# Where the causal mask is added: on TensorE, or on VectorE together with the row maximum

## The chip, the cores and the metric

The kernel runs on one core of a Trainium2 chip. Five engines work side by side, each through its own queue in order: PE (TensorE, matrix products, with PEld for its weight loads), DVE (VectorE), ACT (ScalarE), POOL (GpSimd) and SP (SyncE, which here only issues DMAs). They wait for each other by semaphores. The metric is the device time of one execution in microseconds (us); the median of the runs of the kernel before is 595.66 us (three runs, 595.35 to 595.66).

## The reference

The kernel computes one layer: a layer norm, latent attention with 32 heads, a gate from a linear layer with low-rank experts, and a residual. The change touches only the attention's masked softmax.

```python
B, S, D = 2, 512, 512            # batches, positions, width; 32 heads
q = rms_norm(x @ wq_a.T, q_norm_w) @ wq_b.T          # then rotary on 64 of 192 columns
kv = x @ wkv_a.T                                     # 64 latent columns, 64 rotary ones
k_nope, v = split(rms_norm(kv_c, kv_norm_w) @ wkv_b.T)
scores = (q_nope . k_nope + q_pe . k_pe) * scale     # per head, 512 x 512
scores = where(tril, scores, finfo.min)              # the causal mask
probs = softmax(scores)
out = (probs . v) @ wo.T
x = x + out * silu(base + lora)
```

## The kernel before

Keys and values stay in their latent form, so a head's query is multiplied into that space first. A *unit* is one head of one batch: 512 queries against up to 512 keys. A unit has four *steps* (`qt` 0 to 3), one for each block of 128 queries; a block sees only the keys up to its own, so its scores are 128, 256, 384 or 512 wide (`w`). There are 64 units, 256 steps `n`.

For each step, these stand in a row:

- PE, `scores` (L473): three products with operands split in a high and a low part (L482, written qh·kTh, qh·kTl, ql·kTh in the rows), summed in a PSUM bank `sBank[n % 2]`; then a fourth product (L484) of an identity (`identb`) and a triangle of -1e37 (`mask`), both bf16 and 128 wide, which adds the causal mask to the last block. It tells `s_S`.
- DVE, `row_max` (L1028): waits for `s_S`, reduces the bank to the negated row maximum `nmax` (L1031) and tells `s_max`.
- ACT, `exps` (L648): waits for `s_max`, reads the bank, takes the exponential with `nmax` as bias into `Pr[n % 4]` in SBUF (f32), and sums the row beside it (L653; a second, short record reads that sum). It tells `s_exp`.
- PE, `transposes` (L486): waits for `s_exp` and transposes the blocks of `Pr` (L491).
- ACT `high_probs` (L662) and DVE `low_probs` (L1038) split the transposed block into two f16 parts.
- PE, `times_latents` (L494): multiplies them with the latents (L504), 3 products for each block of keys.

The order on each engine is written out by hand. In step `n`, PE makes `transposes(n)`, `scores(n + 2)`, then the step's *filler*, then `times_latents(n - 2)`. DVE makes `row_max(n + 2)`, then drains the filler of the step before, then `low_probs(n)`. So between the scores of a step and its transposes PE has about one and a half steps of other work. Fillers are given by `fillers` (L72) from the step's place `s` in a turn of 32 steps: `query` for a later unit (L403, 5 products) in 8 places, `out_project` (L431, 6 products) in 8, `out_transposes` (L420) in 4, `absorb` (L388) in 2, `merge` (L412) in 2, and none in the other 8 (0, 1, 4, 9, 23, 25, 28 and 31). Where no filler stands, L504 follows the scores.

A query on its way to the scores of its unit: PE writes it to a bank, ACT copies it (L626), SP swaps rotary pairs by DMA, POOL works three instructions on it (L764, L765, L767), ACT rounds it (`high_query`, L646) and POOL makes the low part (L790), which `scores` awaits at a unit's first step.

Eight turns of 32 steps make the program. The first and the last are written out; the six between are a loop (`Fori`) on PE, DVE, ACT, POOL, and five of them one on SP, in which the counts that a wait looks for come from a register (`W`, L107). Ahead of the first turn stand norms and projections (to about 60 us), behind the last the remaining output products, the gate and the stores.

Of the kernel before, what the change touches and what calls it, by code (L numbers as in the profile page):

```python
# [26 lines left out]
bf16 = mybir.dt.bfloat16  # L27
u32 = mybir.dt.uint32
ALU = mybir.AluOpType
ACT = mybir.ActivationFunctionType  # L30
AX = mybir.AxisListType

P = 128
B, S, D = 2, 512, 512
# [9 lines left out]
HP = 2  # L44
NP = NH // HP
GP = 2
NI = NP // GP
UPI = GP * B * HP
NU = NI * UPI
SPI = UPI * NQ  # L50
# [6 lines left out]
MASKED = -1e37  # L57
GV = 2
NB = 4
CONSTS = 9  # L60


wQ = 0
# [43 lines left out]
def W(it, value, rate):  # L107


    return value if isinstance(it, int) else it * rate + (value - rate)  # L110


def attention_kernel(nc, x, w1, wb, lbt, wp, qw, kvw, bb, cosq, sinq, cosk, sink, identd, maskd, identbd,
                     iotad, out):
    ctx = ExitStack()
    with ctx:
        def sb(name, shape, dt=f32):
            return ctx.enter_context(nc.sbuf_tensor(name, shape, dt))
# [5 lines left out]
        sBank, tBank, oBank, rBank = bank[0:2], bank[2:4], bank[4:6], bank[6:8]  # L124


        ident = sb("ident", [P, P])
        identb = sb("identb", [P, P], bf16)
        mask = sb("mask", [P, P], bf16)
        CQ = sb("CQ", [P, S])  # L130
        SQ = sb("SQ", [P, S])
        CK = sb("CK", [P, NQ, ROPE])
# [6 lines left out]
        iota = sb("iota", [P, NE])  # L139
        lbT = sb("lbT", [P, D])  # L140
# [23 lines left out]
        nmax = sb("nmax", [P, 8])  # L164
        sums = sb("sums", [P, 4, NQ * HP])
# [87 lines left out]
        def _(sp):  # L253
# [21 lines left out]

            sp.wait_ge(s_w1l, 2)
            load(0, 0, 0, 0)
            for dst, src in ((CQ, cosq), (SQ, sinq), (identb, identbd), (mask, maskd), (iota, iotad), (lbT, lbt)):
                sp.dma_start(dst[:], src).then_inc(s_const, 16)
            sp.dma_start(bbb[:, :], bb.partition_broadcast(P)).then_inc(s_const, 16)  # L280
            for h in range(HP):
# [49 lines left out]
        def _(pe):  # L331
# [141 lines left out]
            def scores(it, n):  # L473
                u, qt = unit_of(n), n % NQ
                b = (u // 2) % 2
                if qt == 0:
                    pe.wait_ge(s_ql, W(it, u + 1, UPI))

                w = (qt + 1) * P
                dst = sBank[n % 2]  # L480
                for m, (a, k) in enumerate(((qh, kTh), (qh, kTl), (ql, kTh))):
                    pe.matmul(dst[:, 0:w], a[u % 4][:, qt * P:(qt + 1) * P], k[:, b * S:b * S + w],  # L482
                              start=(m == 0), stop=False)
                pe.matmul(dst[:, w - P:w], identb[:, :], mask[:, :], start=False, stop=True).then_inc(s_S, 1)  # L484

            def transposes(it, n):  # L486
                pe.wait_ge(s_exp, W(it, n + 1, SPI))
# [84 lines left out]
        def _(act):  # L572
# [75 lines left out]
            def exps(it, n):  # L648
                u, qt = unit_of(n), n % NQ
                w = (qt + 1) * P  # L650
                act.wait_ge(s_max, W(it, n + 1, SPI))

                act.activation(Pr[n % 4][:, 0:w], sBank[n % 2][:, 0:w], ACT.Exp, bias=nmax[:, n % 8:n % 8 + 1],  # L653
                               scale=1.0, accum_out=sums[:, (u // 2) % 4, qt * HP + u % 2:qt * HP + u % 2 + 1])\
                   .then_inc(s_exp, 1)

            def high_probs(it, n):
# [200 lines left out]
        def _(dve):  # L858
# [169 lines left out]
            def row_max(it, n):  # L1028
                w = (n % NQ + 1) * P
                dve.wait_ge(s_S, W(it, n + 1, SPI))  # L1030
                dve.tensor_reduce(nmax[:, n % 8:n % 8 + 1], sBank[n % 2][:, 0:w], AX.X, ALU.max, negate=True)\  # L1031
                   .then_inc(s_max, 1)

            def low_probs(it, n):
                w = (n % NQ + 1) * P
# [14 lines left out]
            def step(it, k, s):  # L1050
                n = SPI * k + s
                if n + 2 < NN:
                    row_max(it, n + 2)
                for item in fillers(k, s - 1) if s else ():
                    drain(it, item)
                low_probs(it, n)
                if s % 8 == 3 and n > 8:
                    normalise_block(it, OPI * k + s // 8 - 1)
# [6 lines left out]
            for s in range(SPI):  # L1065
                step(0, 0, s)
                if s >= SPI - NT:

                    dve.memset(acc[:, s - SPI + NT, :], 0.0).then_inc(s_acc0, 1)
            with dve.Fori(1, NI - 1) as i:  # L1070
                for s in range(SPI):
                    step(i, 1, s)
            for s in range(SPI):
                step(NI - 1, NI - 1, s)
            normalise_block(0, NO - 1)
# [32 lines left out]
def _tables():  # L1108

    import numpy as np  # L1110
    freqs = (1.0 / 10000.0 ** (np.arange(0, ROPE, 2, dtype=np.float32) / np.float32(ROPE))).astype(np.float32)
    ang = np.outer(np.arange(S, dtype=np.float32), freqs).astype(np.float32)
    cos, sin = np.cos(ang).astype(np.float32), np.sin(ang).astype(np.float32)
    c2 = np.repeat(cos, 2, axis=1)
    s2 = np.stack([-sin, sin], axis=-1).reshape(S, ROPE)
    scale = np.float32(float(NOPE + ROPE) ** -0.5)
    cosq = np.concatenate([np.ones((KL, S), np.float32), c2.T], axis=0)
    sinq = np.concatenate([np.zeros((KL, S), np.float32), s2.T], axis=0)
    cosk = (c2 * scale).reshape(NQ, P, ROPE).transpose(1, 0, 2)
    sink = (s2 * scale).reshape(NQ, P, ROPE).transpose(1, 0, 2)  # L1120
    mask = np.triu(np.full((P, P), MASKED, np.float32), 1)
    return cosq, sinq, cosk, sink, np.eye(P, dtype=np.float32), mask, np.tile(np.arange(NE, dtype=np.float32), (P, 1))


# [38 lines left out]
```

## Time and profile before

| | before |
|---|---|
| median of the runs | 595.66 us |
| span of the profiled execution, first to last instruction | 593.6 us |
| PE busy / weight loads | 561.3 us / 442.1 us |
| DVE busy | 398.3 us |
| ACT busy | 381.8 us |
| POOL busy | 370.1 us |

The span leaves out 2.06 us of the median, which lie around the first and the last instruction. A PE that shows as busy is not a PE at its peak, since the ends of products are modelled and overlap; what a product costs is read from the starts: from one start to the next. The granted clock of TensorE is 0.990 of full speed over the span.

### The profile page before, as it was taken

Reading aid. Unit: us, or ns where it says so; the run is one execution under the profiler, and the core shown is the slowest. Engines: PE = TensorE matmul, PEld = TensorE weight load, DVE = VectorE, ACT = ScalarE, POOL = GpSimd, SP = SyncE. Lnnn points to the kernel's source line nnn. Section 1 sums busy time; section 2 is a strip of 40 time slices with the busy share of each in tenths; the row PEclk is TensorE's granted clock in tenths of the full one; section 3 lists DMA queues with packets and bytes.
Section 4 is the critical chain, followed back from the end, with each engine's and each line's share of the span. In section 5 each row is a group of like instructions: output and inputs, shape, how many; then the busy total and the mean of one; then the engine's idle time right before and its main releaser. Section 6 shows DMA issues by size and latency. Waiting matters only on the chain.

```text
span 593.6 us, 14460 instructions
## 1 busy us (share of the span) xinstructions
PE 561.3 (95%) x4880; PEld 442.1 (74%) x4880; DVE 398.3 (67%) x899; ACT 381.8 (64%) x1050; POOL 370.1 (62%) x317
## 2 busy tenths in 40 slices
PE   4888999999999999999999999999999999999854
PEld 4766777777777878787777877787878777877643
DVE  5987674487566766676567666766676657766777
ACT  3534564478567866787578757876687658856650
POOL 0546475367647774777657765785668657874365
PEclk9998999999999999999999999999999999999997
DMA  8530020032102310131013100320023001200043
GB/s 287 157 112 1 9 50 10 10 89 62 47 20 58 90 49 11 46 106 49 9 49 97 49 18 20 111 64 18 9 90 78 27 18 57 59 19 19 1 144 141
DMA packets 16156, 35.00 MB, mean 59 GB/s; under 512 B 3648, under 2 KB 4160, under 8 KB 16000
## 3 DMA queue, kind: packets, MB, share of 16 engines
q1 hardware_dynamic: 15696, 33.64, 19.5%
q10 hardware_dynamic: 432, 1.00, 0.4%
q8 instruction: 16, 0.26, 0.2%
q14 instruction: 12, 0.10, 0.0%
HBM read 24.53 MB, written 2.10 MB: 45 GB/s over the span
## 4 chain that ended last, share of the span: by engine, by line
PE 85%; DVE 10%; issue 2%; ACT 2%; DMA 1%; SPq 0%; ACTq 0%; DVEq 0%
PE bank L482 20%; PE bank L431 15%; PE bank L403 13%; PE bank L491 13%; PE bank L504 9%; PE bank L447 3%; PE bank L484 3%; PE bank L412 3%; PE bank L388 2%; PE bank L420 2%; PE bank L352 1%; PE bank L468 1%; DVE nmax L1031 1%; DMA xin<-in_x 1%; DVE xn L877 1%
## 5 line engine op out<-in xcount | busy, mean ns | idle before, releaser
L1031 DVE TENSOR_REDUCE nmax<-bank 128x1 f32<-128x128 f32 (+3 forms) x256 | 124.8, 488 | 145.1 <-PE bank L484 144.4
L653 ACT ACTIVATE probs<-bank,nmax 128x128 f32<-128x128 f32 (+3 forms) x256 | 135.4, 529 | 102.8 <-DVE nmax L1031 102.5
L790 POOL TENSOR_TENSOR ql<-q,qh 128x512 fp32r<-128x512 f32 x64 | 82.4, 1288 | 154.3 <-ACT qh L646 154.2
L662 ACT ACTIVATE probsTh<-bank 128x128 f16<-128x128 f32 (+3 forms) x256 | 110.6, 432 | 44.9 <-PE bank L491 44.7
L1038 DVE SCALAR_TENSOR_TENSOR probsTl<-bank,probsTh 128x128 f16<-128x128 f32 (+3 forms) x256 | 123.8, 484 | 9.4 <-ACT probsTh L662 8.3
L491 PE MATMUL bank<-ident,probs 128*128 128x128 f32 x640 | 120.4, 286 | 4.2 <-DVE probsTl L1038 2.2
L482 PE MATMUL bank<-kTh,qh 128*128 128x128 f32 (+3 forms) x256 | 100.9, 394 | 0.0
L504 PEld LDWEIGHTS bank<-ch,probsTh 128*128 128x128 f16 x640 | 59.7, 99 | 46.9 <-issue 33.4
L764 POOL TENSOR_TENSOR q<-q,CQ 64x512 f32<-64x512 f32 x61 | 78.1, 1281 | 9.9 <-DMA qs<-q 2.7
L504 PE MATMUL bank<-ch,probsTh 128*128 128x64 f16 x640 | 84.3, 195 | 0.0
L504 PE MATMUL bank<-ch,probsTl 128*128 128x64 f16 x640 | 83.0, 193 | 0.0
L504 PE MATMUL bank<-cl,probsTh 128*128 128x64 f16 x640 | 83.0, 193 | 0.0
L482 PE MATMUL bank<-kTl,qh 128*128 128x128 f32 (+3 forms) x256 | 82.7, 323 | 0.0
L482 PE MATMUL bank<-kTh,ql 128*128 128x128 f32 (+3 forms) x256 | 82.5, 322 | 0.0
L767 POOL TENSOR_TENSOR q<-q,qs 64x512 f32<-64x512 f32 x61 | 78.2, 1281 | 4.8
L765 POOL TENSOR_TENSOR qs<-qs,SQ 64x512 f32<-64x512 f32 x61 | 78.5, 1286 | 0.0
L491 PEld LDWEIGHTS bank<-ident,probs 128*128 128x128 f32 x640 | 69.1, 141 | 6.1 <-ACT probs L653 2.5
L403 PE MATMUL bank<-R,QWh 128*128 128x512 f32 x192 | 70.8, 423 | 1.7 <-DVE R L920 1.7
L504 PEld LDWEIGHTS bank<-cl,probsTh 128*128 128x128 f16 x640 | 58.8, 98 | 3.1 <-issue 2.7
L431 PE MATMUL bank<-Mh,OTh 128*128 128x512 f32 x128 | 55.9, 437 | 4.0 <-DVE OTl L940 4.0
L484 PE MATMUL bank<-mask,identb 128*128 128x128 bf16 x256 | 58.8, 230 | 0.0
L504 PEld LDWEIGHTS bank<-ch,probsTl 128*128 128x128 f16 x640 | 58.7, 98 | 0.0
(136 smaller groups left out, 1142.7 us busy)
## 6 DMA issues: line engine op xcount, KB each, us to landing
Wbuf<-in_wp SPq DMA_DIRECT2D x16, 576.0 KB, 3.9
qs<-q SPq DMA_DIRECT2D x122, 64.0 KB, 2.0
Wbuf<-in_wp SPq DMA_DIRECT2D x16, 448.0 KB, 3.5
xin<-in_x SPq DMA_DIRECT2D x8, 256.0 KB, 4.9
Wbuf<-in_x SPq DMA_DIRECT2D x1, 2048.0 KB, 9.8
out<-acc SPq DMA_DIRECT2D x8, 256.0 KB, 2.0
Wbuf<-in_wb SPq DMA_DIRECT2D x1, 1024.0 KB, 8.4
Wbuf<-in_w ACTq DMA_DIRECT2D x2, 456.0 KB, 5.4
```

Of the source, the lines that this page charges most:

```text
L403: mm = pe.matmul(dst[:, :], w[:, c, h, :], r[:, cols], start=(n == 0), stop=(n == 4))
L431: mm = pe.matmul(dst[:, :], (OTh, OTl)[a][:, j, t * P:(t + 1) * P], (Mh, Ml)[b][:, j, :], start=(n == 0), stop=(n == 3 * GP - 1))
L482: pe.matmul(dst[:, 0:w], a[u % 4][:, qt * P:(qt + 1) * P], k[:, b * S:b * S + w], start=(m == 0), stop=False)
L491: mm = pe.transpose(tBank[n % 2][:, k * P:(k + 1) * P], Pr[n % 4][:, k * P:(k + 1) * P], ident[:, :])
L504: mm = pe.matmul(dst, a[n % 4][:, k * P:(k + 1) * P], c[:, b * NQ + k, :], start=(m == 0), stop=(m == last))
L653: act.activation(Pr[n % 4][:, 0:w], sBank[n % 2][:, 0:w], ACT.Exp, bias=nmax[:, n % 8:n % 8 + 1], scale=1.0, accum_out=sums[:, (u // 2) % ...
L662: act.activation(Ph[n % 4][:, 0:w], tBank[n % 2][:, 0:w], ACT.Copy, scale=PS).then_inc(s_ph, 1)
L765: pool.tensor_tensor(qs[i][KL:P, :], qs[i][KL:P, :], SQ[KL:P, :], ALU.mult).then_inc(s_qv, 1)
L767: pool.tensor_tensor(q32[i][KL:P, :], q32[i][KL:P, :], qs[i][KL:P, :], ALU.add).then_inc(s_qa, 1)
L790: pool.tensor_tensor(ql[u % 4][:, :], q32[u % 2][:, :], qh[u % 4][:, :].bitcast(f32), ALU.subtract)\
L1031: dve.tensor_reduce(nmax[:, n % 8:n % 8 + 1], sBank[n % 2][:, 0:w], AX.X, ALU.max, negate=True)\
L1038: dve.scalar_tensor_tensor(out=Pl[n % 4][:, 0:w], in0=tBank[n % 2][:, 0:w], scalar=PS, in1=Ph[n % 4][:, 0:w], op0=ALU.mult, op1=ALU.subtra ...
```

## The change

The fourth product of `scores` goes, and with it `identb`. The mask becomes 128 x 512 with zeros in all but its last 128 columns, so that its last `w` columns fit any step. `row_max` becomes one `tensor_tensor_reduce`: it adds the mask's columns to the bank, scales by -1, writes the result in f32 to `Pr[n % 4]`, and folds a minimum into `nmax`, which is the negated row maximum as before. The exponential reads `Pr` and writes it in place, with scale -1. `scores(n + 2)` now awaits `s_max` of step `n`, since DVE is the bank's only reader; `row_max(n)` awaits `s_T` of step `n - 4`, since it writes the buffer which those transposes read. On DVE the six turns of the loop are written out, with constants in the waits.

```diff
-        identb = sb("identb", [P, P], bf16)
-        mask = sb("mask", [P, P], bf16)
+        mask = sb("mask", [P, S], bf16)
...
                 dst = sBank[n % 2]
+                if n >= 2:
+                    pe.wait_ge(s_max, W(it, n - 1, SPI))
                 for m, (a, k) in enumerate(((qh, kTh), (qh, kTl), (ql, kTh))):
-                    pe.matmul(dst[:, 0:w], a[u % 4][:, qt * P:(qt + 1) * P], k[:, b * S:b * S + w],
-                              start=(m == 0), stop=False)
-                pe.matmul(dst[:, w - P:w], identb[:, :], mask[:, :], start=False, stop=True).then_inc(s_S, 1)
+                    mm = pe.matmul(dst[:, 0:w], a[u % 4][:, qt * P:(qt + 1) * P], k[:, b * S:b * S + w],
+                                   start=(m == 0), stop=(m == 2))
+                mm.then_inc(s_S, 1)
...
-                act.activation(Pr[n % 4][:, 0:w], sBank[n % 2][:, 0:w], ACT.Exp, bias=nmax[:, n % 8:n % 8 + 1],
-                               scale=1.0, accum_out=sums[:, (u // 2) % 4, qt * HP + u % 2:qt * HP + u % 2 + 1])\
+                act.activation(Pr[n % 4][:, 0:w], Pr[n % 4][:, 0:w], ACT.Exp, bias=nmax[:, n % 8:n % 8 + 1],
+                               scale=-1.0, accum_out=sums[:, (u // 2) % 4, qt * HP + u % 2:qt * HP + u % 2 + 1])\
...
                 dve.wait_ge(s_S, W(it, n + 1, SPI))
-                dve.tensor_reduce(nmax[:, n % 8:n % 8 + 1], sBank[n % 2][:, 0:w], AX.X, ALU.max, negate=True)\
-                   .then_inc(s_max, 1)
+                if n >= 4:
+                    dve.wait_ge(s_T, W(it, n - 3, SPI))
+                dve.tensor_tensor_reduce(Pr[n % 4][:, 0:w], sBank[n % 2][:, 0:w], mask[:, S - w:S], -1.0, 3e38,
+                                         ALU.add, ALU.min, nmax[:, n % 8:n % 8 + 1]).then_inc(s_max, 1)
...
-            with dve.Fori(1, NI - 1) as i:
+            for k in range(1, NI - 1):
                 for s in range(SPI):
-                    step(i, 1, s)
+                    step(k, k, s)
...
-    mask = np.triu(np.full((P, P), MASKED, np.float32), 1)
+    mask = np.triu(np.full((P, S), MASKED, np.float32), S - P + 1)
```

How PE's queue reads in the loop, at a step whose filler is an output product. Before (waits stand in brackets; a register instruction sets what a later wait looks for):

```order
L491 MATMUL bank<-ident,probs 128x128 [waits probsT_low,row_exp]
L491 MATMUL bank<-ident,probs 128x128 x3
L482 MATMUL bank<-kTh,qh 128x256
L482 MATMUL bank<-kTl,qh 128x256
L482 MATMUL bank<-kTh,ql 128x256
L484 MATMUL bank<-mask,identb 128x128
L377 REGISTER_ALU
L431 MATMUL bank<-Mh,OTh 128x512 [waits filler_drained]
```

The same place on PE now:

```order
L492 MATMUL bank<-ident,probs 128x128 [waits probsT_low,row_exp]
L492 MATMUL bank<-ident,probs 128x128 x3
L483 MATMUL bank<-kTh,qh 128x256 [waits row_max]
L483 MATMUL bank<-kTl,qh 128x256
L483 MATMUL bank<-kTh,ql 128x256
L376 REGISTER_ALU
L430 MATMUL bank<-Mh,OTh 128x512 [waits filler_drained]
```

One product is gone between the scores and the filler, and the first product of the scores has a wait for `row_max`, behind a transpose that waits for the exponential of the same step.

How DVE's queue reads at the fifth and sixth step of a middle turn. Before, in the loop (L930 drains an `absorb`):

```order
L1030 REGISTER_ALU
L1031 TENSOR_REDUCE nmax<-bank 128x1 [waits scores]
L928 ISA
L930 TENSOR_TENSOR QWl<-bank,QWh 128x4x64 [waits filler_high]
L1038 SCALAR_TENSOR_TENSOR probsTl<-bank,probsTh 128x128 [waits probsT_high]
L1030 REGISTER_ALU
L1031 TENSOR_REDUCE nmax<-bank 128x1 [waits scores]
L1038 SCALAR_TENSOR_TENSOR probsTl<-bank,probsTh 128x256 [waits probsT_high]
```

The same two steps now, in the second turn as it is written out (the two ISA rows are the combined instruction and the reading of its minimum):

```order
L1034 ISA probs,nmax<-bank,mask 128x384 [waits probsT,scores]
L1034 ISA nmax 128x1
L931 TENSOR_TENSOR QWl<-bank,QWh 128x4x64 [waits filler_high]
L1041 SCALAR_TENSOR_TENSOR probsTl<-bank,probsTh 128x128 [waits probsT_high]
L1034 ISA probs,nmax<-bank,mask 128x512 [waits probsT,scores]
L1034 ISA nmax 128x1
L1041 SCALAR_TENSOR_TENSOR probsTl<-bank,probsTh 128x256 [waits probsT_high]
```

Each row maximum is two instructions in place of one, in the same position ahead of the drains and `low_probs`; the register instructions are gone.

## Rows read from the trace of the kernel before

**Rows 1.** The page: busy time of the engines; the chain by line.

```profile
PE 561.3 (95%) x4880; PEld 442.1 (74%) x4880; DVE 398.3 (67%) x899; ACT 381.8 (64%) x1050; POOL 370.1 (62%) x317
...
PE bank L482 20%; PE bank L431 15%; PE bank L403 13%; PE bank L491 13%; PE bank L504 9%; PE bank L447 3%; PE bank L484 3%; PE bank L412 3%; PE bank L388 2%; PE bank L420 2%; PE bank L352 1%; PE bank L468 1%; DVE nmax L1031 1%; DMA xin<-in_x 1%; DVE xn L877 1%
```

**Rows 2.** Stretches: length, busy us of each engine (instructions), clock, DMA share, GB/s.

```profile
126.00:137.00 11.00, 10.09 (x103) 7.46 (x103) 9.66 (x23) 8.19 (x24) 6.47 (x6) 1.00 0.36 92
...
258.00:320.00 62.00, 61.98 (x579) 48.90 (x578) 40.98 (x90) 44.31 (x123) 42.23 (x35) 1.00 0.18 51
...
550.00:566.00 16.00, 13.52 (x154) 10.15 (x152) 11.63 (x25) 12.06 (x33) 4.22 (x4) 1.00 0.08 22
```

**Rows 3.** PE in time (start, length, instruction): the mask product before an output product.

```profile
300.00 0.23 PE L484 MATMUL bank<-mask,identb 128*128 128x128 bf16 x1
300.04 0.48 PE L431 MATMUL bank<-Mh,OTh 128*128 128x512 f32 x1
300.36 0.40 PE L431 MATMUL bank<-Ml,OTh 128*128 128x512 f32 x1
300.59 0.39 PE L431 MATMUL bank<-Mh,OTl 128*128 128x512 f32 x1
```

**Rows 4.** PE in time: the mask product before L504, and before a merge.

```profile
306.62 0.23 PE L484 MATMUL bank<-mask,identb 128*128 128x128 bf16 x1
306.69 0.19 PE L504 MATMUL bank<-ch,probsTh 128*128 128x64 f16 x1
...
307.53 0.23 PE L484 MATMUL bank<-mask,identb 128*128 128x128 bf16 x1
307.69 1.08 PE L412 MATMUL bank<-Wbuf 128*64 128x512 f32 x4
```

**Rows 5.** DVE groups: busy us, mean ns; by line: least, median, most ns.

```profile
L1031 DVE TENSOR_REDUCE nmax<-bank 128x1 f32<-128x512 f32 x64 | 44.1, 690 | 64.1 <-PE bank L484 64.1
...
L1038 DVE SCALAR_TENSOR_TENSOR probsTl<-bank,probsTh x256: 276/482/692, 66.2 to 568.5; 128x128 f16<-128x128 f32 x64, 128x384 f16<-128x384 f32 x64
...
L888 DVE CUSTOM_DVE_ANT_0 qn<-pr x8: 357/397/1432, 15.2 to 45.1; 128x192 f32<-128x192 f32 x8
```

**Rows 6.** DVE and POOL in time: the start's combined instructions, two inputs in SBUF.

```profile
32.65 1.30 POOL L814 TENSOR_TENSOR wbl<-Wbuf,wbh 128x512 fp32r<-128x512 f32 x1
32.73 1.43 DVE L888 CUSTOM_DVE_ANT_0 qn<-pr 128x192 f32<-128x192 f32 x1
...
34.10 0.21 DVE L890 CUSTOM_DVE_ANT_0 cf<-pr 128x64 f32<-128x64 f32 x1
34.24 0.08 DVE L890 DVE_READ_ACCUMULATOR2_ANT ms<- 128x1 f32 x1
```

**Rows 7.** ACT groups: a copy of 512 columns from SBUF and from PSUM.

```profile
L646 ACT ACTIVATE qh<-q 128x512 fp32r<-128x512 f32 x64 | 39.8, 622 | 5.0 <-POOL q L804 3.5
...
L626 ACT ACTIVATE q<-bank 128x512 f32<-128x512 f32 x61 | 36.5, 598 | 7.9 <-PE bank L403 6.6
```

**Rows 8.** In time, around a turn's start: scores of step 97 to scores of step 100.

```profile
258.34 0.23 PE L484 MATMUL bank<-mask,identb 128*128 128x128 bf16 x1
258.61 0.42 DVE L1031 TENSOR_REDUCE nmax<-bank 128x1 f32<-128x256 f32 x1
259.07 0.47 ACT L653 ACTIVATE probs<-bank,nmax 128x256 f32<-128x256 f32 x1 [0.29 <-DVE nmax L1031]
...
259.77 0.41 PE L491 MATMUL bank<-ident,probs 128*128 128x128 f32 x2
260.23 1.29 POOL L790 TENSOR_TENSOR ql<-q,qh 128x512 fp32r<-128x512 f32 x1 [1.73 <-ACT qh L646]
261.57 0.33 PE L482 MATMUL bank<-kTh,qh 128*128 128x128 f32 x1
```

**Rows 9.** ACT and PE in time: an exponential's end and its transposes elsewhere in a turn.

```profile
316.59 0.19 ACT L653 ACTIVATION_READ_ACCUMULATOR probs<-bank,nmax 128x1 f32 x1
...
317.40 0.53 PE L491 MATMUL bank<-ident,probs 128*128 128x128 f32 x3
```

More of the change, by code:

```diff
@@ L59 @@
 NB = 4
-CONSTS = 9
+CONSTS = 8
 wQ = 0
@@ L110, in W, with attention_kernel @@
     return value if isinstance(it, int) else it * rate + (value - rate)
-def attention_kernel(nc, x, w1, wb, lbt, wp, qw, kvw, bb, cosq, sinq, cosk, sink, identd, maskd, identbd,
+def attention_kernel(nc, x, w1, wb, lbt, wp, qw, kvw, bb, cosq, sinq, cosk, sink, identd, maskd,
                      iotad, out):
@@ L277, in _ @@
             load(0, 0, 0, 0)
-            for dst, src in ((CQ, cosq), (SQ, sinq), (identb, identbd), (mask, maskd), (iota, iotad), (lbT, lbt)):
+            for dst, src in ((CQ, cosq), (SQ, sinq), (mask, maskd), (iota, iotad), (lbT, lbt)):
                 sp.dma_start(dst[:], src).then_inc(s_const, 16)
@@ L1149 @@
     arrays_in = [a["x"], w1, wb, lbt, wp, a["q_norm_w"], a["kv_norm_w"], a["b_base"], cosq, sinq, cosk, sink,
-                 ident, mask.astype(ml_dtypes.bfloat16), ident.astype(ml_dtypes.bfloat16), iota]
+                 ident, mask.astype(ml_dtypes.bfloat16), iota]
     names = ["x", "w1", "wb", "lbt", "wp", "qw", "kvw", "bb", "cosq", "sinq", "cosk", "sink", "ident", "mask",
-             "identb", "iota"]
+             "iota"]
     nc = _bacc.Bacc("TRN2", target_bir_lowering=False, num_devices=1)
```

## The prediction

> **What bounds the kernel now.** I read the page's busy times and its chain first, then the stretches, then PE's starts. PE is busy for 561.3 of 593.6 us, and every long entry of the chain is a PE line; the mask product L484 has 3% of it [rows 1]. That average hides three kinds of stretch. In a middle turn of the loop PE is busy for 61.98 of 62 us, with DVE at 40.98, ACT at 44.31 and POOL at 42.23 [rows 2]: there PE alone sets the pace. From 126 to 137 us, at the end of the first turn, DVE is busy for 9.66 of 11 us and PE for 10.09; from 550 to 566 us, in the last turn, PE has 13.52 of 16 [rows 2]. In those two the chain through DVE and ACT ends last, and PE's time is worth little. The reader is to see that in the middle turns PE works without a break, so a product that leaves PE is time that leaves the kernel, as long as no other engine takes its place.
>
> **What PE gives back.** A product's price is what it does to the starts behind it. Before an output product, L484 starts at 300.00, the first L431 at 300.04, the second at 300.36, the third at 300.59 [rows 3]. An L431 takes 0.23 from start to start, so without L484 the second would stand 0.23 behind the place where L484 now is, in place of 0.36: the mask product costs 0.12 (0.13 by rounded starts), of which 0.04 is in front of the first L431 and the rest shows one product later. I read this as the f32 weights of the next product, which L484 with its 128 columns is too short to cover. I take the same 0.12 before a query (L403, also 512 wide). Where L504 follows, L484 costs 0.07 (306.62 to 306.69), and before a merge at most 0.16 (307.53 to 307.69) [rows 4]; for the merge I take 0.11, between the two; for the transposes of outputs and `absorb`, which have no row here, 0.07.
>
> By the list of fillers a turn has 8 queries and 8 output products (16 x 0.12 = 1.92), 8 places without a filler (0.56), 4 output transposes (0.28), 2 `absorb` (0.14) and 2 merges (0.22): 3.12 us. Eight turns make 25.0; the last turn has three queries fewer, which leaves 24.8. The other reading, that only the step from L484 to the next start goes, gives 16 x 0.04 + 14 x 0.07 + 2 x 0.16 = 1.94 a turn, 15.5 us; the chain's 3% stands between them with 18 [rows 1]. I take 24.8, since starts are what the time is made of.
>
> **What DVE gets.** The combined instruction is in the trace at the start, on two SBUF inputs: 64 columns run from 34.10 to the end of the reading of the sum at 34.32, so 0.22 us in all, reading included [rows 6]; 192 columns take 0.36 at the least, the reading mostly inside [rows 5]. That is 0.14 for 128 more columns, and 512 columns come to 0.36 + 320 x 0.0011 = 0.71, against 0.69 for the reduction [rows 5]. No row has it on a PSUM input. From above it is bounded by L1038, which like it reads a PSUM bank and an SBUF tile (0.692 at most) [rows 5], plus a whole reading of 0.08 [rows 6]: 0.77, or 0.08 more than now. From below by no change, as nothing is taken away from it. I take 0.02 more, by the row of the same instruction: 256 x 0.02 = 5 us on DVE, at most 20. In a middle turn DVE goes from 41 to at most 43.5 of 59 us, so its share is no bound.
>
> **What ACT gets.** The exponential reads SBUF in place of PSUM. A copy of 512 columns takes 622 ns from SBUF and 598 from PSUM [rows 7]; I take 0.02 more for each exponential, 6 us on an engine that is idle for a quarter of the turn.
>
> The Trainium skill (VectorE: DVE Perf Modes, The TRN2 errata) prices this move against the change: a fixed 224 cycles for ScalarE from SBUF and 172 from PSUM, which is 0.043 us as an estimate, almost twice the 0.024 of the rows. By it the sum below would be 0.1 us worse; the measurement decides.
>
> **The new waits.** PE's wait for `row_max` of step n stands behind the transposes of n, which wait for the exponential of n, which waited for that same maximum: it is always fulfilled, and costs 0. Behind it are queued the scores and the filler. DVE's wait for the transposes of n - 4 is fulfilled since PE made them two steps before it could make these scores: 0. The written-out loop takes register instructions off DVE and adds program to be fetched; nothing in the rows shows DVE waiting for its program in the first turn, which is written out already, so 0.
>
> **What is late next.** From a step's scores to its transposes the row maximum and the exponential lie beside PE's other work. The typical place has cushion: at 316.59 + 0.19 an exponential ends, and its transposes start at 317.40, 0.62 later [rows 9]. The change takes from this cushion 0.1 to 0.2 of PE's work and adds 0.04 on DVE and ACT, so it holds. `low_probs` is behind the row maximum and the drains in DVE's queue, and gets the same 0.02 to 0.08 late. The cushion is gone at each turn's start, where three steps in a row (31, 0 and 1) have no filler. There the chain from the scores of 97 (end 258.57) through maximum (258.61), exponential (259.07), rounded query and POOL's low part (260.23 to 261.52) ends in the scores of step 100 at 261.57 [rows 8]: 3.00 us, and PE waits for its end. This chain starts 0.07 earlier and gets 0.04 longer, while the three mask products inside it (0.2) buy nothing: loss 0.18 at each of six such starts, 1.1 us. In the stretch from 126 to 137, which holds the seventh, six steps' gain (0.6) goes and DVE adds 0.2: 0.8. From 550 to 566 ten steps' gain (0.8) goes and DVE adds 0.2: 1.0. Loss in all 2.9; with 0.08 on each maximum 4.4.
>
> **The sum.** 24.8 - 2.9 = 21.9 off the span of 593.6: 571.7. The median lies 2.06 above that span, and nothing at the kernel's ends changes but one small load: **573.8 us**. With the dear maximum it is 575.3; with no loss at all 570.9.
>
> **Rivals.**
>
> *The smaller gain.* If the late second product of rows 3 stays late without L484, PE gives back 15.5 to 18 us, of which 2.9 to 4.4 are lost: 580 to 584.6. For it: the chain's own 3%. Against it: from one f32 product to the next, without a small one between, rows 3 show 0.23 each time.
>
> *POOL holds the row maximum (ends slower).* At the start, L888 took 1.43 us in place of 0.36: it began at 32.73, just behind POOL's L814, which ran from 32.65 to 33.95 [rows 5, 6]. It reads SBUF twice. The new instruction reads one (the mask) and writes another. If it were held in the same way, POOL's 42.23 of 62 us [rows 2] would mean a hold in 0.68 of the cases, of 0.64 on average (half of 1.28): 0.44 for each maximum, 1.28 at worst. At a turn's start three steps have no cushion (1.3 us), about ten more have 0.3 to 0.7 and would lose 0.15 each (1.5), and POOL, held in turn, adds some 0.2 to the query's chain: 3.0 us a turn, 24 in all, and 598 us. It decides from a mean hold of about 0.4 us on. Against it: L1038, which also reads a bank and an SBUF tile, never took over 0.692 in 256 times beside the same POOL [rows 5].
>
> The Trainium skill (SBUF — State Buffer, SBUF: two separate sides) says that VectorE and GpSimd exclude each other for a whole instruction where VectorE has two SBUF inputs. The trace agrees on L888, and by that rule the new instruction, with one, is free, which leaves 573.8.
>
> *The change doesn't carry its price.* The instruction may be far slower on a PSUM input than on SBUF. Each maximum would have to be some 0.5 us longer, for cushions such as that of rows 9 to be used up. If half of a turn's steps then waited 0.2, that is 3.2 us a turn, 25 in all, and the gain would be gone: 599; a third of that would still be 582.
>
> **How the numbers follow.** Forecast 0.75 (its own range 570 to 578), smaller gain 0.13, hold by POOL 0.07, a far slower instruction 0.05 (0.01 faster, 0.02 the same, 0.02 slower). The range from 570 to 582 takes in the first case and a half of the second, about 0.81. A measurement here tells apart about 0.2%, 1.2 us: faster 0.89, same 0.02, slower 0.09.
>
> **What would show it.** Right: middle turns that are 3 us shorter, with PE still at 99%; no record of L484; the first f32 product behind the scores 0.23 from the next in place of 0.32; the combined instruction at 0.69 to 0.77 for 512 columns whatever POOL does; PE's wait at a turn's start longer by 0.2. Wrong: instances of the combined instruction that end with a POOL instruction; transposes that wait for the exponential in more than three steps of a turn; a second product that still starts 0.3 late. What would make the whole wrong is a DVE queue that falls behind in the middle turns, where I count on 15 us of idle time.

## The result and the profile after

The kernel after takes 575.93 us (median of four runs, 574.41 to 576.26) against 595.52 before (with a fourth run of that kernel, so not the 595.66 of the earlier table): a ratio of 0.9673, 95% interval 0.966 to 0.9686. It is 19.6 us faster; 573.8 was forecast, and 575.93 lies in the range. The profiled execution is the one of 574.41, with a span of 572.6.

The page of the kernel after, busy time by engine and the chain by line (before: [rows 1]), and two stretches by the view of windows (columns as in [rows 2]): the end of the first turn, and a whole middle turn.

```profile
PE 537.8 (94%) x4624; PEld 430.1 (75%) x4624; DVE 400.6 (70%) x1155; ACT 385.3 (67%) x1050; POOL 370.7 (65%) x317
...
PE bank L483 20%; PE bank L430 14%; PE bank L492 13%; PE bank L402 13%; PE bank L505 10%; PE bank L411 3%; PE bank L387 2%; PE bank L419 2%; PE bank L446 2%; PE bank L467 1%; PE bank L351 1%; DVE probs L1034 1%; DVE acc L1084 1%; DMA xin<-in_x 1%; DVE probsTl L1041 1%
```

```profile
122.00:134.00 12.00, 10.38 (x107) 7.73 (x107) 10.54 (x31) 9.19 (x27) 7.40 (x7) 1.00 0.38 101
250.00:309.53 59.53, 59.45 (x545) 47.70 (x544) 41.14 (x122) 44.59 (x123) 42.21 (x35) 1.00 0.19 53
```

256 products are gone from PE (4880 to 4624), and no other engine has taken its place: in a middle turn PE is busy for 59.45 of 59.53 us, and DVE, ACT and POOL are idle for 14.9 us or more. At the end of the first turn DVE is now busy for 10.54 of 12 us and PE for 10.38; before, PE was still ahead there, with 10.09 of 11 against 9.66 [rows 2]. The rest of the document measures turns by PE's starts, from the first transpose of one turn to that of the next, the last one to the transposes of its last step; middle turns are the third to the sixth. So read, the gain between the first transposes of the first turn and those of the last step is 18.20 us (499.89 to 481.69), where 21.9 was forecast:

| | before | after | gain | forecast |
|---|---|---|---|---|
| first turn | 69.58 | 67.63 | 1.95 | 3.12 - 0.8 = 2.32 |
| second turn | 62.29 | 60.08 | 2.21 | 2.94 |
| third to seventh, mean | 61.93 | 59.55 | 2.38 | 3.12 - 0.18 = 2.94 |
| last turn | 58.38 | 56.22 | 2.15 | 3.12 - 0.15 - 1.0 = 1.97 |

The two spans differ by 21.0, 2.8 more than that: 2.0 ahead of the first turn (its first transposes start at 64.80 before and at 62.83 after) and 0.8 behind the last (28.9 against 28.1). Most of this is the clock's, not the change's. The windows of before (first row) and of after (second) at the same products of the start:

```profile
55.00:58.50 3.50, 3.50 (x11) 2.72 (x10) 2.26 (x9) 1.69 (x2) 2.61 (x3) 0.58 0.02 5
```

```profile
53.00:57.00 4.00, 3.10 (x15) 2.58 (x15) 3.51 (x13) 0.91 (x2) 2.72 (x3) 1.00 0.02 4
```

In the profiled execution of before TensorE's granted clock fell to 0.58 there (its lower level, 1.2 GHz, for most of the stretch), and L447, the base products, stood 0.43 us apart in place of 0.23. In both kernels PE had just come back to work after 2.2 us of idle time. The twelve products behind that idle time take 4.45 us in before and 2.88 in after, so 1.6 of the 2.0. Such a fall of the clock doesn't go with the change: from 53 to 60 us the mean clock is 0.76 in before, in e1_loop_only and in e2_no_product, which lacks the product, and 1.00 in after and in e3_both, which has it. Behind the last turn, the kernels after, e2_no_product and e8_all, at a mean clock of 0.93 to 0.94, take 28.1, and the others but e4_two_sbuf, at 0.75 to 0.90, take 28.9 to 29.8.

What lies outside the stretch from the first to the last transposes took 93.7 us in before and 90.9 in after; in the kernels below it took 92.2 without the product (e2_no_product), 92.3 with it (e3_both), and 94.5 in e7_fill_turn_start. So it varies by 3.6 us between executions, with or without the product, and the lengths of turns are the steadier measure: the middle turns take 61.91 to 61.93 in before, and 61.93 to 61.94 in e1_loop_only, which has the same work on PE.

### The profile page after: what moved, and what is told of

Its sections match the earlier page's. It is cut to its first block, busy times and chain, and to the rows that moved or that the text cites. A ratio compares the mean times of both kernels' runs of the same rounds, so it can differ in the third digit from the quotient of the medians.

```text
span 572.6 us, 14134 instructions
## 1 busy us (share of the span) xinstructions
PE 537.8 (94%) x4624; PEld 430.1 (75%) x4624; DVE 400.6 (70%) x1155; ACT 385.3 (67%) x1050; POOL 370.7 (65%) x317
## 4 chain that ended last, share of the span: by engine, by line
PE 82%; DVE 11%; issue 3%; ACT 2%; DMA 1%; POOL 0%; SPq 0%; ACTq 0%; POOLq 0%
PE bank L483 20%; PE bank L430 14%; PE bank L492 13%; PE bank L402 13%; PE bank L505 10%; PE bank L411 3%; PE bank L387 2%; PE bank L419 2%; PE bank L446 2%; PE bank L467 1%; PE bank L351 1%; DVE probs L1034 1%; DVE acc L1084 1%; DMA xin<-in_x 1%; DVE probsTl L1041 1%
## 5 line engine op out<-in xcount | busy, mean ns | idle before, releaser
L1034 DVE CUSTOM_DVE_ANT_0 probs<-bank,mask 128x128 f32<-128x128 f32 (+3 forms) x256 | 124.5, 487 | 122.1 <-PE bank L483 119.8
L654 ACT ACTIVATE probs<-probs,nmax 128x128 f32<-128x128 f32 (+3 forms) x256 | 143.8, 562 | 86.2 <-DVE nmax L1034 84.8
L663 ACT ACTIVATE probsTh<-bank 128x128 f16<-128x128 f32 (+3 forms) x256 | 109.2, 426 | 36.4 <-PE bank L492 33.6
L505 PEld LDWEIGHTS bank<-ch,probsTh 128*128 128x128 f16 x640 | 58.1, 98 | 57.5 <-issue 40.3
L483 PE MATMUL bank<-kTh,qh 128*128 128x128 f32 (+3 forms) x256 | 100.9, 394 | 0.0
L505 PE MATMUL bank<-ch,probsTh 128*128 128x64 f16 x640 | 84.9, 196 | 0.0
L765 POOL TENSOR_TENSOR q<-q,CQ 64x512 f32<-64x512 f32 x61 | 78.2, 1282 | 9.6 <-POOL QWl L755 2.7
L505 PE MATMUL bank<-ch,probsTl 128*128 128x64 f16 x640 | 83.0, 193 | 0.0
L505 PE MATMUL bank<-cl,probsTh 128*128 128x64 f16 x640 | 83.0, 193 | 0.0
L483 PE MATMUL bank<-kTl,qh 128*128 128x128 f32 (+3 forms) x256 | 82.5, 322 | 0.0
L483 PE MATMUL bank<-kTh,ql 128*128 128x128 f32 (+3 forms) x256 | 82.5, 322 | 0.0
L768 POOL TENSOR_TENSOR q<-q,qs 64x512 f32<-64x512 f32 x61 | 78.2, 1282 | 4.8
L402 PE MATMUL bank<-R,QWh 128*128 128x512 f32 x192 | 69.3, 415 | 1.9 <-DVE R L921 1.7
L505 PEld LDWEIGHTS bank<-cl,probsTh 128*128 128x128 f16 x640 | 58.9, 99 | 3.1 <-issue 2.7
L505 PEld LDWEIGHTS bank<-ch,probsTl 128*128 128x128 f16 x640 | 58.7, 98 | 0.0
L430 PE MATMUL bank<-Mh,OTh 128*128 128x512 f32 x128 | 50.7, 396 | 4.3 <-DVE OTl L941 4.0
L483 PEld LDWEIGHTS bank<-kTh,qh 128*128 128x128 f32 x256 | 51.0, 199 | 1.4 <-POOL ql L791 1.3
```

Of the source, the lines that this page charges most:

```text
L402: mm = pe.matmul(dst[:, :], w[:, c, h, :], r[:, cols], start=(n == 0), stop=(n == 4))
L430: mm = pe.matmul(dst[:, :], (OTh, OTl)[a][:, j, t * P:(t + 1) * P], (Mh, Ml)[b][:, j, :], start=(n == 0), stop=(n == 3 * GP - 1))
L483: mm = pe.matmul(dst[:, 0:w], a[u % 4][:, qt * P:(qt + 1) * P], k[:, b * S:b * S + w], start=(m == 0), stop=(m == 2))
L505: mm = pe.matmul(dst, a[n % 4][:, k * P:(k + 1) * P], c[:, b * NQ + k, :], start=(m == 0), stop=(m == last))
L654: act.activation(Pr[n % 4][:, 0:w], Pr[n % 4][:, 0:w], ACT.Exp, bias=nmax[:, n % 8:n % 8 + 1], scale=-1.0, accum_out=sums[:, (u // 2) % 4, ...
L663: act.activation(Ph[n % 4][:, 0:w], tBank[n % 2][:, 0:w], ACT.Copy, scale=PS).then_inc(s_ph, 1)
```

## Experiments

The theory was: the gain is the product's leaving PE, and DVE and ACT take almost nothing back. The rivals were a gain from the written-out loop, a dear combined instruction, and a hold by POOL.

**e1_loop_only**: the kernel before, with DVE's loop written out.

```diff
-            with dve.Fori(1, NI - 1) as i:
+            for k in range(1, NI - 1):
                 for s in range(SPI):
-                    step(i, 1, s)
+                    step(k, k, s)
```

> The kernel before, with DVE's six middle turns written out and nothing else: the mask stays on PE, the reduction and the exponential read the bank. My theory: register instructions and the loop's branch on DVE hide behind its waits for PE, so a middle turn stays at 61.9 us and the time at 595.5, within 1.2. Rival: part of the gain of 19.6 us comes from DVE being relieved of the loop; then this kernel alone is faster by several us, seen in shorter turns.

Measured: 595.44 us, ratio 0.9994 [0.9981, 1.0007]; the middle turns 61.93 to 61.94. The loop is worth nothing either way.

**e2_no_product**: the kernel before, without L484, and nothing else.

```diff
-                    pe.matmul(dst[:, 0:w], a[u % 4][:, qt * P:(qt + 1) * P], k[:, b * S:b * S + w],
-                              start=(m == 0), stop=False)
-                pe.matmul(dst[:, w - P:w], identb[:, :], mask[:, :], start=False, stop=True).then_inc(s_S, 1)
+                    mm = pe.matmul(dst[:, 0:w], a[u % 4][:, qt * P:(qt + 1) * P], k[:, b * S:b * S + w],
+                                   start=(m == 0), stop=(m == 2))
+                mm.then_inc(s_S, 1)
```

> The kernel before with PE's mask product left out and nothing put in its place, so the scores are not masked: the price of the product on PE alone. My theory: the product's place on PE is the whole of the gain, and DVE and ACT take back under 1 us; so the middle turns are 59.4 to 59.5 us (59.53 in the changed kernel, 61.92 before) and the time is 574.5 to 576. Rival 1, that PE gives back the 3.1 us a turn of the prediction and DVE and ACT take 0.6 of it: then turns of 58.8 to 58.9 us here, and some 570. Rival 2, that the change gains by something else than this product: turns well above 60.

Measured: 575.82 us, ratio 0.968 [0.9657, 0.9702]; middle turns 59.42 to 59.46. That is 2.48 a turn for the product, of which the kernel after keeps 2.39. The whole gain is here, and so is the whole shortfall against 3.12.

**e3_both**: the kernel after, with a fourth product put back into `scores`, which adds the mask's first 128 columns, all zeros (`identb` is loaded again).

```diff
...
-                                   start=(m == 0), stop=(m == 2))
-                mm.then_inc(s_S, 1)
+                                   start=(m == 0), stop=False)
+                pe.matmul(dst[:, w - P:w], identb[:, :], mask[:, 0:P], start=False, stop=True).then_inc(s_S, 1)
```

> The changed kernel with the product of 128 columns put back on PE, now with the zero columns of the mask, so that it adds nothing: DVE's combined instruction and ACT's reading from SBUF are priced alone, in the order of before. My theory: the row maximum is 8 ns longer and the exponential 35 ns, both inside the cushions except at a turn's start, so the middle turns are 61.95 to 62.05 us against 61.92 before, and the time is 595.5 to 597. Rival: the longer chain costs 0.6 us a turn, which is what the gain fell short by: turns of 62.5, and 600.

Measured: 596.38 us, ratio 1.0016 [1.0002, 1.0029]; middle turns 61.97 to 62.00. What DVE and ACT got costs 0.07 a turn against before, and 0.10 by e2_no_product against after; from the first to the last transposes that is 0.8 and 1.0 us.

**e4_two_sbuf**: the kernel after, with the combined instruction on two SBUF inputs; ACT copies the bank to `Pr` ahead of it.

```diff
+                act.wait_ge(s_S, W(it, n + 1, SPI))
+                if n >= 4:
+                    act.wait_ge(s_T, W(it, n - 3, SPI))
+                act.activation(Pr[n % 4][:, 0:w], sBank[n % 2][:, 0:w], ACT.Copy).then_inc(s_cp, 1)
                 act.wait_ge(s_max, W(it, n + 1, SPI))
...
-                dve.tensor_tensor_reduce(Pr[n % 4][:, 0:w], sBank[n % 2][:, 0:w], mask[:, S - w:S], -1.0, 3e38,
+                dve.wait_ge(s_cp, W(it, n + 1, SPI))
+                dve.tensor_tensor_reduce(Pr[n % 4][:, 0:w], Pr[n % 4][:, 0:w], mask[:, S - w:S], -1.0, 3e38,
```

> The changed kernel, but ACT first copies the scores from the bank to SBUF, and the combined instruction reads that copy and the mask: two inputs in SBUF in place of one. It asks whether the rival of the prediction (POOL holds the row maximum) was a danger at all. If the place of the inputs decides: the records of the combined instruction for 512 columns reach from 0.69 to about 2 us, many of them ending with a POOL instruction, while in the changed kernel none was over 0.693. If the instruction is free of POOL wherever its inputs lie: 0.65 to 0.70 here too. The kernel is slower in any case, since ACT gets 256 copies of 0.25 to 0.6 us, some 110 us on an engine with 190 us idle, and they lie in the chain from the scores to the transposes: 620 to 680 us.

Measured: 765.26 us in one run, far above what was expected; the granted clock is 0.938 over its span. The combined instruction at 512 columns, by groups (busy us, mean ns), and by line (least, median, most ns) in e4_two_sbuf, with an instance in time beside POOL:

```profile
L1037 DVE CUSTOM_DVE_ANT_0 probs<-probs,mask 128x512 f32<-128x512 f32 x64 | 76.0, 1187 | 69.8 <-ACT probs L656 69.7
...
L1037 DVE CUSTOM_DVE_ANT_0 probs<-probs,mask x256: 260/692/1631, 60.3 to 732.6; 128x128 f32<-128x128 f32 x64, 128x384 f32<-128x384 f32 x64
...
408.41 1.27 POOL L773 TENSOR_TENSOR q<-q,qs 64x512 f32<-64x512 f32 x1
408.90 1.32 DVE L1037 CUSTOM_DVE_ANT_0 probs<-probs,mask 128x512 f32<-128x512 f32 x1 [1.49 <-ACT probs L656]
```

and the same groups in the kernel after, with the exponential's:

```profile
L1034 DVE CUSTOM_DVE_ANT_0 probs<-bank,mask 128x512 f32<-128x512 f32 x64 | 44.1, 689 | 55.3 <-PE bank L483 55.1
...
L1034 DVE CUSTOM_DVE_ANT_0 probs<-bank,mask x256: 227/460/693, 59.4 to 542.9; 128x128 f32<-128x128 f32 x64, 128x384 f32<-128x384 f32 x64
...
L654 ACT ACTIVATE probs<-probs,nmax 128x512 f32<-128x512 f32 x64 | 46.3, 724 | 47.4 <-DVE nmax L1034 47.3
```

With one SBUF input no instance of 256 goes over 693 ns; with two the mean at 512 columns is 1187 and the most 1631. In the rows the instruction starts at 408.90 while POOL works until 409.68, and then takes 0.54 until 410.22. So the hold of rows 5 and 6 is real, and the bank as an input is what spares the kernel after from it. How much of the 190 us is the hold isn't told apart: DVE waits 267.8 us for the copies in this kernel (the view of L1037), so the longer chain from scores to copy to maximum to exponential has its part in it.

The Trainium skill (SBUF — State Buffer, SBUF: two separate sides) has VectorE and GpSimd exclude each other where VectorE reads two SBUF inputs; these rows agree, 1187 against 689 ns.

Then it was asked where the forecast gain of the middle turns had gone. Three places in PE's starts answered, and four kernels followed.

**e6_wide_first**: the kernel after, with the scores of a unit's first step 256 wide in place of 128.

```diff
-                    mm = pe.matmul(dst[:, 0:w], a[u % 4][:, qt * P:(qt + 1) * P], k[:, b * S:b * S + w],
+                    v = max(w, 2 * P)
+                    mm = pe.matmul(dst[:, 0:v], a[u % 4][:, qt * P:(qt + 1) * P], k[:, b * S:b * S + v],
```

> The changed kernel, with the scores of the first block of a unit computed 256 wide in place of 128 (the second half is not used). It asks why a query behind these narrow scores gained 0.08 us and an output product behind wide ones 0.12. In the changed kernel the first query product is 0.284 us ahead of the second, the first output product 0.23. My theory: a product of 128 columns is too short to cover the next f32 weight load, so three of them in a row leave one load uncovered; with 256 columns the 0.284 falls to 0.23, while the three score products get 0.06 + 0.01 + 0.01 longer: 0.03 more for each of 8 queries, a turn of 59.7 to 59.8 us. Rival: the 0.05 belongs to the query itself (its wait, its operands); then 0.284 stays, and a turn takes 60.1 to 60.2.

PE in time around the first products of a query (start, length, instruction; x2 where two stand in one row): in before, in after, and in e6_wide_first, whose L484 are its scores (the last row there is a weight load).

```profile
261.84 0.27 PE L482 MATMUL bank<-kTh,ql 128*128 128x128 f32 x1
261.96 0.23 PE L484 MATMUL bank<-mask,identb 128*128 128x128 bf16 x1
262.00 0.71 PE L403 MATMUL bank<-R,QWh 128*128 128x512 f32 x2
262.54 0.39 PE L403 MATMUL bank<-R,QWl 128*128 128x512 f32 x1
```

```profile
253.20 0.27 PE L483 MATMUL bank<-kTh,ql 128*128 128x128 f32 x1
253.31 0.68 PE L402 MATMUL bank<-R,QWh 128*128 128x512 f32 x2
253.82 0.40 PE L402 MATMUL bank<-R,QWl 128*128 128x512 f32 x1
```

```profile
254.54 0.28 PE L484 MATMUL bank<-kTh,ql 128*128 128x256 f32 x1
254.66 0.63 PE L402 MATMUL bank<-R,QWh 128*128 128x512 f32 x2
255.13 0.40 PE L402 MATMUL bank<-R,QWl 128*128 128x512 f32 x1
...
254.90 0.19 PEld L402 LDWEIGHTS bank<-R,QWl 128*128 128x128 f32 x1
```

Two products of a query take 0.54 in before and 0.51 in after, where two undisturbed ones take 0.46: the second still stands 0.05 late without L484. A query always stands behind the scores of a unit's first step, 128 wide. With those at 256 the two take 0.47; over all queries between 100 and 500 us the median step from the first to the second is 0.285 in after and 0.235 in e6_wide_first. So 128-wide products leave the second product behind them late, be it the mask's or the scores' own. That this is the loading of the f32 weights, as the theory has it, is not shown: such a load takes 0.19, but the 256-wide scores, which leave nothing late, start only 0.118 to 0.120 apart, hardly more than the 128-wide ones. The kernel itself takes 577.07 us in one run (turns 59.62 to 59.66, a little below what was expected): the wider scores cost more than they give.

**e5_drain_first**: the kernel after, with DVE draining an output product ahead of the row maximum of the same step, not behind it.

```diff
+                items = fillers(k, s - 1) if s else ()
+                for item in items:
+                    if item[0] == "out":
+                        drain(it, item)
                 if n + 2 < NN:
                     row_max(it, n + 2)
-                for item in fillers(k, s - 1) if s else ():
-                    drain(it, item)
+                for item in items:
+                    if item[0] != "out":
+                        drain(it, item)
```

> The changed kernel, with the drain of an output product moved ahead of the row maximum in DVE's queue. In the changed kernel two queries of a turn (places 14 and 22) start 0.233 and 0.308 us behind the scores, against 0.112 in the other six: 0.12 and 0.20 us of waiting. My theory: they wait for their PSUM bank, which DVE drains behind a row maximum; with the drain first both start at 0.11, a middle turn goes from 59.53 to about 59.2 us, and the time from 575.9 to about 573.7. Rival: they wait for something else (the copy of an earlier query by ACT), and nothing moves; or the row maximum gets late behind the drains, and other transposes wait: 59.6 us or more.

At places 14 and 22 a query needs the bank that an output product filled two fillers earlier. PE and DVE in time at place 14: in before, in after, and in e5_drain_first.

```profile
285.40 0.68 DVE L955 TENSOR_TENSOR acc<-acc,bank 128x512 f32<-128x512 f32 x1
286.04 0.23 PE L484 MATMUL bank<-mask,identb 128*128 128x128 bf16 x1
286.13 0.73 PE L403 MATMUL bank<-R,QWh 128*128 128x512 f32 x2
```

```profile
275.64 0.68 DVE L956 TENSOR_TENSOR acc<-acc,bank 128x512 f32<-128x512 f32 x1
276.14 0.27 PE L483 MATMUL bank<-kTh,ql 128*128 128x128 f32 x1
276.38 0.72 PE L402 MATMUL bank<-R,QWh 128*128 128x512 f32 x2
```

```profile
275.47 0.69 DVE L956 TENSOR_TENSOR acc<-acc,bank 128x512 f32<-128x512 f32 x1 [0.49 <-PE bank L430]
277.82 0.28 PE L483 MATMUL bank<-kTh,ql 128*128 128x128 f32 x1
277.94 0.68 PE L402 MATMUL bank<-R,QWh 128*128 128x512 f32 x2
```

In before the drain ends at 286.08 and the query starts 0.05 later; in after 276.32 and 0.06 later. The query waited for the drain in both, and L484 stood in that wait, so at these two places its leaving gives nothing. With the drain ahead of the maximum the query starts 0.12 behind the scores. Measured: 575.23 us, ratio 0.966 [0.9637, 0.9683]; turns 59.26 to 59.30, 0.25 less than after; the time itself can't be told from that of after. The two places gain 0.42 (0.18 and 0.24); a new wait takes part of it back, where the transposes of place 24 now wait for `low_probs` of two steps before (e5_drain_first, in time):

```profile
297.05 0.55 DVE L1041 SCALAR_TENSOR_TENSOR probsTl<-bank,probsTh 128x384 f16<-128x384 f32 x1
297.54 0.19 PE L505 MATMUL bank<-ch,probsTl 128*128 128x64 f16 x1
297.74 0.30 PE L492 MATMUL bank<-ident,probs 128*128 128x128 f32 x1
```

0.20 from the last L505 to the transposes, where PE's step is 0.03 elsewhere.

**e7_fill_turn_start**: the kernel after, with two output products of each turn but the first moved from places 7 and 11 to places 0 and 1.

```diff
...
-OUT_STEPS = [7, 8, 11, 12, 15, 16, 17, 20]
+OUT_STEPS = [0, 1, 8, 12, 15, 16, 17, 20]
+FFN_STEPS = [7, 8, 11, 12, 15, 16, 17, 20]
```

> The changed kernel, with two output products moved from places 7 and 11 of a turn to 0 and 1 (in every turn but the first), where PE waits. My theory: the 0.41 us of waiting at a turn's start (0.19 before step 0, 0.06 before step 1, 0.16 before the scores of step 4) is the latency of scores, maximum, exponential, rounded query and POOL's low part, with too little of PE's work beside it; 2.7 us of products moved there cover it, so a middle turn goes from 59.53 to 59.1 or 59.2 us and the time to about 573. Rival: the waiting belongs to the loop's end itself (branch, register counts); then it stays and turns remain at 59.5. A second rival: two drains of 0.68 us on DVE at that place make the maximum late, and the waiting moves to steps 2 and 3.

The start of the fourth turn in the kernel after, in time (before: [rows 8]):

```profile
248.86 0.69 DVE L941 TENSOR_TENSOR OTl<-bank,OTh 128x512 fp32r<-128x512 f32 x1 [0.82 <-ACT OTh L633]
249.47 0.55 DVE L1041 SCALAR_TENSOR_TENSOR probsTl<-bank,probsTh 128x384 f16<-128x384 f32 x1
249.93 0.41 DVE L1034 CUSTOM_DVE_ANT_0 probs<-bank,mask 128x256 f32<-128x256 f32 x1
250.07 0.33 PE L492 MATMUL bank<-ident,probs 128*128 128x128 f32 x1
...
250.27 0.69 DVE L1041 SCALAR_TENSOR_TENSOR probsTl<-bank,probsTh 128x512 f16<-128x512 f32 x1
...
250.39 0.51 ACT L654 ACTIVATE probs<-probs,nmax 128x256 f32<-128x256 f32 x1 [0.21 <-DVE nmax L1034]
...
250.80 0.19 ACT L654 ACTIVATION_READ_ACCUMULATOR probs<-probs,nmax 128x1 f32 x1
...
251.10 0.41 PE L492 MATMUL bank<-ident,probs 128*128 128x128 f32 x2
...
251.59 1.28 POOL L791 TENSOR_TENSOR ql<-q,qh 128x512 fp32r<-128x512 f32 x1 [1.47 <-ACT qh L647]
...
252.92 0.33 PE L483 MATMUL bank<-kTh,qh 128*128 128x128 f32 x1
```

PE waits three times: for `low_probs`, which ends at 250.02 (0.19), for the exponential, whose reading of the sum ends at 250.99, or the next `low_probs`, which ends at 250.96 (0.06; the rows don't tell which of the two is the last), and for POOL's low part, which ends at 252.87 (0.23). In e7_fill_turn_start the second and the third are gone; the first stays, since the moved products come behind it, and a new one of 0.20 stands ahead of the transposes of place 8, which lost their filler. Measured: 575.69 us, ratio 0.9677 [0.9659, 0.9696], not to be told from the kernel after; turns 59.37, 0.16 less, about half of what was expected.

**e8_all**: both edits.

> The changed kernel with both edits, the drain ahead of the row maximum and the two output products at a turn's start: what is left to gain if the waits found are all that PE still waits for in a turn. My theory: 0.32 and 0.35 to 0.41 us add up, a turn of 58.8 to 58.9 us and 570.5 to 571.5. Rival: one wait hides the other, or the drains in front of the maximum fall on the turn's start and cost there what they gain elsewhere: 59.1 to 59.3 us and 573.

Measured: 573.31 us (five runs, 573.16 to 573.92), ratio 0.964 [0.9623, 0.9656], an interval that lies wholly below that of the kernel after; turns 59.17, 0.36 less than after, nearly the sum of the two (0.25 + 0.16). That is less than expected, by the two new waits (0.18 and 0.20). It is the fastest kernel here.

## Why the prediction was right, and where its terms were off

**What bounds the kernel: right.** PE has 99.9% of a middle turn in after, and e2_no_product gives the whole gain.

**What PE gives back: the late second product was right, two prices were too high.** Behind an output product the row that was asked for is there; PE of after, in time (before: [rows 3]):

```profile
289.49 0.34 PE L483 MATMUL bank<-kTh,ql 128*128 128x384 f32 x1
289.67 0.39 PE L430 MATMUL bank<-Mh,OTh 128*128 128x512 f32 x1
289.90 0.40 PE L430 MATMUL bank<-Ml,OTh 128*128 128x512 f32 x1
290.13 0.39 PE L430 MATMUL bank<-Mh,OTl 128*128 128x512 f32 x1
```

0.23 from the first L430 on, 0.36 no more. By the median of the six middle turns, place by place, from transposes to transposes:

| filler | places | forecast each | measured each | turn: forecast | turn: measured |
|---|---|---|---|---|---|
| output product | 8 | 0.12 | 0.125 | 0.96 | 1.00 |
| query | 8 | 0.12 | 0.077 | 0.96 | 0.62 |
| none | 8 | 0.07 | 0.054 | 0.56 | 0.43 |
| output transposes | 4 | 0.07 | 0.079 | 0.28 | 0.31 |
| `absorb` | 2 | 0.07 | 0.131 | 0.14 | 0.26 |
| merge | 2 | 0.11 | 0.072 | 0.22 | 0.14 |
| sum | | | | 3.12 | 2.76 |

(Where places wait, at the turn's start and at 14 and 22, the price is that of the places of their kind that don't.) The step that failed is "I take the same 0.12 before a query (L403, also 512 wide)": what counts is not only the product behind L484 but also the one ahead of it. Ahead of an output product stand scores of 256 columns or more, ahead of a query always 128, and e6_wide_first shows that these leave the second product late by themselves; that it is the f32 weights that come late, as the prediction read it, isn't shown. This is 0.34 a turn and the largest error; the places without a filler and the merges were 0.21 too dear together, and `absorb`, which had no row, with the other two 0.20 too cheap.

**The new waits and what is late next: one was missed.** The start of a turn costs 0.18 by places, as forecast, and for the reason given: from the first product of the scores of step 97 to that of step 100 PE takes 3.67 us in before, 3.61 in e2_no_product and 3.68 in after, so of the three mask products only the one ahead of the row maximum shows, and DVE and ACT add 0.07 (0.04 by e3_both against before), where 0.04 was taken. Of the chain in rows 8, POOL's low part indeed comes last at the scores of step 100, and `low_probs` at the turn's first transposes, which the prediction had only as late, not as a wait. The losses taken for the end of the first turn (0.8) and for the last turn (1.0) come out at 0.7 and at 0.4 by the prices of the table; the stretch in the last turn was taken as dearer than it is. Not foreseen was the bank of the queries at places 14 and 22: L484 was cover for a wait for DVE's drain, 0.09 and 0.10 a turn, which e5_drain_first shows by taking the wait away. 2.76 - 0.18 - 0.19 = 2.39, the gain measured. So the shortfall of 0.55 in a middle turn is 0.36 of prices and 0.19 of this wait.

**What DVE gets: right, even less.** The combined instruction takes 689 ns at 512 columns, the reduction 690 [rows 5]; from the start of the maximum to the end of its reading is 8 ns longer in the median, where 20 were taken and 80 was the bound. The reading lies almost wholly inside.

**What ACT gets: right in size.** The exponential at 512 columns takes 724 ns against 688 before (581 to 615 at 384), 36 more where 24 were taken, and ACT's 14.9 idle us of a turn hide nearly all of it, as e3_both shows. The Trainium skill's price (VectorE: DVE Perf Modes, The TRN2 errata), an estimate of 43 ns, is as far above the measured 26 to 36 of the four widths, 33 in the mean, as mine was below.

**The rivals.** The smaller gain was right in its reason for queries, and only there: its 15.5 to 18 are some 11 to 15 with the losses, and the 18.2 measured lie between these and the 21.9 of the forecast. POOL doesn't hold the instruction (at most 693 ns), and the far slower instruction on a PSUM input isn't there.

**The total** is off by 2.1 us, less than the 3.7 that the turns fell short; that it came out nearer than its terms is luck. The two profiled executions differ by a further 2.8 outside the turns, where the clock fell in one and not in the other; in the medians some 1.4 us of the gain lies there. Nothing in the change explains that part, and the kernels above vary by as much there; it stays open what share of it is chance.

## What to carry to other kernels

A product on the engine that bounds the kernel is worth its whole step from start to start, including what it makes late one product further on; but look at the products on both sides, since a short one ahead keeps the next one late after the change. Where a place waits for another engine, work that is taken from the bound engine just ahead of that wait is worth nothing, so go through the places of a turn one by one and note which start on a semaphore. A mask or a bias can ride on a row maximum for almost nothing (here 0.07 to 0.10 us in a turn of 60) if the bank stays one of the inputs; read from SBUF on both sides it meets GpSimd.

## What the runs showed of the hardware

- f32 products (operands declared as f32r, which the rows show as f32) of 128 columns start 0.112 us apart and those of 256 columns 0.118 to 0.120 (L483 in after, L484 in e6_wide_first; medians ahead of queries): the short ones cost almost what the twice as long ones do. f16 products of 64 columns (L505) start 0.03 apart, with their loads of 98 ns in parallel.
- The combined add, scale and minimum, which also writes its result to SBUF, takes no longer than a plain reduction of the same bank: 689 against 690 ns at 512 columns, 285 against 285 at 128.
- With two inputs in SBUF the same instruction took 260 to 1631 ns beside a working GpSimd, and GpSimd's L773 took 1487 ns in the mean, against 1282 for the same line of the kernel after (L768).
- The granted clock was 0.58 over 3.5 us at the start in the profiled execution of the kernel before, and 1.00 at the same products in that of after; twelve products took 4.45 us in the one and 2.88 in the other. Other kernels showed the same fall or not, with the product and without it.
